# Zeroing only the unused rows of an expert row area, and collecting every second step

### What does this kernel compute?

```python
xn = _layernorm(x, axis=-1)                       # x: (16, 512, 128)
# attention: 16 heads of width 8, one shared key and value head
latent = xn @ Wc_down
q = (latent @ Wq_up).reshape(B, T, 16, 8)
kv = latent @ Wkv_up
k, v = kv[..., :8], kv[..., 8:]
att = einsum('bthd,bsd->bhts', q, k) * scale      # causal, then softmax
y = einsum('bhts,bsd->bthd', softmax(att), v).reshape(B, T, 128) @ Wc_proj
# experts
w = softmax(xn @ Wg + bg)
top_w, top_idx = top_k(w, 2)
top_w = top_w / (top_w.sum(-1, keepdims=True) + 1e-8)
for e in range(8):
    h = gelu(xn @ W1[e] + b1[e], approximate=False)    # 128 -> 512
    out = out + cw[:, e:e+1] * (h @ W2[e] + b2[e])     # cw: top_w at top_idx, else 0
out = layernorm(out) * gamma + beta
return x + y + out
```

### What was edited?

The 13 zeroing DMAs go. When VectorE knows how many rows each expert has, it computes the indices of the rows that no token takes (39 * 512 - 2 * 8192 = 3584 rows, 28 groups of 128), and GpSimd writes zeroes there by 28 indirect DMAs in steps 31 to 33, 10 to a step, in front of the weights' loads; SyncE waits for them before it loads the blocks. `FFN_AT` becomes 34, and `MOE_AT`, which was 34, 36, 39, 41 ... 71, becomes 35, 37, 39 ... 65. SyncE's part of steps 1 to 3 moves behind the front's stores, and its load for step 0 moves up to the third batch of the front. The source of the zeroes shrinks from 1536 to 128 columns. The diff, without declarations and constants:

```diff
@@ -44,8 +44,7 @@
 NBLK = 2 * NB * T // BLK + E - 1
 ROWS = NBLK * BLK
 WROW = 2 * F + D + FC
-ZDMAS = 13
-ZCOLS = ROWS * D // (P * ZDMAS)
+NPAD = (ROWS - 2 * NB * T) // P
 SCALE = 1.0 / float(DH) ** 0.5
 EPS_LN = 1e-5
 EPS_GATE = 1e-8
...
@@ -104,8 +104,10 @@
 PX_AT = (LAG["mx"] + 3, LAG["mx"] + 4)
 SC_FROM = LAG["mx"] + 5
 SC_TILES = 3
-FFN_AT = SC_FROM + -(-NT // SC_TILES) + 2
-MOE_AT = tuple(FFN_AT + 1 + (b * 5) // 2 for b in range(NB))
+PAD_FROM = SC_FROM + -(-NT // SC_TILES)
+PAD_TILES = 10
+FFN_AT = PAD_FROM + -(-NPAD // PAD_TILES)
+MOE_AT = tuple(FFN_AT + 1 + 2 * b for b in range(NB))
 
 
 def at(u, what):
...
@@ -332,6 +336,7 @@
                         sp.wait_ge(s["xb_ps"], j - NX + 1)
                     sp.dma_start(xg[:, j % NX, :], xs_blk[j, :, :]).then_inc(s_xg[j % NX], 16)
 
+                sp.wait_ge(ld["zero"], 16 * NPAD)
                 for k in range(NSC):
                     sp.wait_ge(s_sc[k], SC_DMAS * (NB // NSC))
                 for k in range(NXT):
...
@@ -383,9 +388,9 @@
                 sp.wait_ge(s["xl"], b + 1)
                 sp.dma_start(xhl[b, :, :, :].rearrange("r p t -> p r t"), xt[:, b % NXT, :, :].bitcast(F32))\
                     .then_inc(s_xw[b % NXT], 16)
-                if b in EARLY:
-                    step(EARLY[b])
-            for u in range(len(EARLY), STEPS):
+                if b == 2:
+                    attn_in(0)
+            for u in range(1, STEPS):
                 if u == FFN_AT:
                     experts()
                 step(u)
...
@@ -745,9 +750,6 @@
                 act.wait_ge(s["lg_ps"], (k + 1) * T // (2 * RC) // TT)
                 copy(lv[:, k * T // (2 * RC):(k + 1) * T // (2 * RC), :, :].rearrange("p t r c -> p (t r c)"), ps[:, PS_LG + k, :])\
                     .then_inc(s["lv"], 1)
-            act.wait_ge(s["zt"], 1)
-            for k in range(ZDMAS):
-                act.dma_start(xs_zero[k, :, :], zt[:, :]).then_inc(ld["zero"], 16)
             for u in range(len(EARLY), STEPS):
                 if u == FFN_AT:
                     experts()
...
@@ -817,7 +819,7 @@
                 else a.rearrange("p (j e) -> p j e", e=1).to_broadcast([P, a.shape[1], n])
             rank = all_t(cst[:, C_FIRST:C_FIRST + E])
             held = lambda k, back=0: cnt[:, k, :, PAD - back:PAD - back + NT]
-            blocks, ends, start = (tb8[:, i, :] for i in range(3))
+            blocks, ends, start, rows_of, left, gaps = (tb8[:, i, :] for i in range(6))
 
             def pick(o, top):
 
...
@@ -862,9 +864,22 @@
                     then(dve.tensor_reduce(ends, sums, AX_X, ALU.add))
                     then(dve.tensor_tensor(start, ends, blocks, ALU.subtract))
                     then(dve.tensor_scalar(start, start, float(BLK), None, ALU.mult))
+                    then(dve.tensor_copy(rows_of, total.rearrange("p e a -> p (e a)")))
+                    then(dve.scalar_tensor_tensor(out=left, in0=blocks, scalar=float(BLK), in1=rows_of, op0=ALU.mult,
+                                                  op1=ALU.subtract))
+                    then(dve.tensor_tensor(sums, cst[:, C_UPTO:C_UPTO + E * E].rearrange("p (e m) -> p e m", e=E),
+                                           over(left, 1, E), ALU.mult))
+                    then(dve.tensor_reduce(gaps, sums, AX_X, ALU.add))
+                    past = tbq[:, :].rearrange("p (j e) -> p j e", e=E - 1)
+                    then(dve.tensor_tensor(past, over(cst[:, C_PAD:C_PAD + NPAD], 0, E - 1), over(gaps[:, 0:E - 1], 1, NPAD),
+                                           ALU.is_ge))
+                    then(dve.tensor_tensor(past, past, over(rows_of[:, 1:E], 1, NPAD), ALU.mult))
+                    then(dve.tensor_reduce(tbp[:, :], past, AX_X, ALU.add))
+                    dve.scalar_tensor_tensor(out=pidx[:, :], in0=tbp[:, :], scalar=rows_of[:, 0:1],
+                                             in1=cst[:, C_PAD:C_PAD + NPAD], op0=ALU.add, op1=ALU.add).then_inc(s["pads"], 1)
+                if part == 4:
                     then(dve.tensor_tensor(held(1), held(0, 1),
                                            start.rearrange("p (e a) -> p e a", a=1).to_broadcast([P, E, NT]), ALU.add))
-                if part == 4:
                     dve.wait_ge(s["px_ps"], 2)
                     dve.tensor_tensor(lg[:, :, :], misc.rearrange("p (t e) -> p t e", e=E),
                                       held(1).rearrange("p e t -> p t e"), ALU.add).then_inc(s["pxr"], 1)
...
@@ -1041,12 +1056,19 @@
                 b, i = n // TT, n % TT
                 if n == 0:
                     pool.wait_ge(s["slots"], 1)
-                    pool.wait_ge(ld["zero"], 16 * ZDMAS)
                 if i == 0 and b >= NSC:
                     pool.wait_ge(s_sc[b % NSC], SC_DMAS * (b // NSC))
                 for k in range(2):
                     pool.indirect_dma_start(xs_rows, bass.IndirectOffsetOnAxis(slots[:, n, k:k + 1], 0),
                                             xr[:, b, bass.ts(i, D)], None).then_inc(s_sc[b % NSC], 16)
+
+            def blank(c):
+
+                if c == 0:
+                    pool.wait_ge(s["pads"], 1)
+                    pool.wait_ge(s["zt"], 1)
+                pool.indirect_dma_start(xs_rows, bass.IndirectOffsetOnAxis(pidx[:, c:c + 1], 0), zt[:, :], None)\
+                    .then_inc(ld["zero"], 16)
 
             def weights(j):
 
...
@@ -1111,6 +1133,9 @@
                     if b > 0:
                         pool.wait_ge(s_kpad[(b - 1) % 2], ((b - 1) // 2 + 1) * KEY_DMAS)
                     pool.tensor_tensor(kf[:, :], kvs[:, :], kh[:, :].bitcast(F32), ALU.subtract).then_inc(s["kf"], 1)
+                for c in range(NPAD):
+                    if u == PAD_FROM + c // PAD_TILES:
+                        blank(c)
                 for n in range(NT):
                     if u == SC_FROM + n // SC_TILES:
                         scatter(n)
```

More of the change, by code:

```diff
@@ L67 @@
 C_ROW = C_SPAN + NBLK
-C_END = C_ROW + 1
+C_PAD = C_ROW + 1
+C_END = C_PAD + NPAD
 R_MAX = 3 * DH
@@ L147, in build @@
         widx = sb("widx", [P, NBLK], U32)
+        pidx = sb("pidx", [P, NPAD], U32)
+        zt = sb("zt", [P, D])
         vv = sb("vv", [P, NT, 32])
@@ L189, in build @@
         ones = R("ones", [2, T], F32R)
-        zt = R("zt", [P, ZCOLS])
         stats = R("stats", [P, 2, TT, 6])
@@ L206, in build @@
         rk = R("rk", [P, NT])
-        tb8 = R("tb8", [P, 3, E])
+        tb8 = R("tb8", [P, 6, E])
         tb128 = R("tb128", [P, E * NFULL])
@@ L211, in build @@
         tbw = R("tbw", [P, NBLK * (E - 1)])
+        tbp = R("tbp", [P, NPAD])
+        tbq = R("tbq", [P, NPAD * (E - 1)])
         scope_r.close()
@@ L248, in build @@
                  "stat", "mv", "veps", "rstd", "xn", "xT_ps", "xh", "xc", "xl", "lg_ps", "lv", "lt", "rexp", "sq", "sel",
-                 "px_ps", "pxr", "slots", "plan", "gate",
+                 "px_ps", "pxr", "slots", "pads", "plan", "gate",
                  "kv_ps", "kh", "kvs", "kf", "q_ps", "qh", "qr", "qs", "mx_ps", "mx", "nm1",
@@ L266, in build @@
         xs_rows = xs.rearrange("u (c d) -> (u c) d", c=BC)
-        xs_zero = xs.rearrange("(k p u) f -> k p (u f)", k=ZDMAS, p=P)
         xs_blk = xs.rearrange("(j p) f -> j p f", p=P)
@@ L1184 @@
     const[:, C_ROW] = row
+    const[:, C_PAD:C_PAD + NPAD] = row[:, None] + P * _np.arange(NPAD)[None, :]
     w2 = _np.asarray(inputs["L0_ffn_W2"]).reshape(E, FC, P, D).transpose(0, 2, 1, 3).reshape(E, P, F)
```

### What does the profiler show before the change?

How to read it: one execution, slowest core, us unless ns; L and a number is a source line. 1 busy time by engine, 2 the same in 40 slices (tenths; PEclk the granted TensorE clock), 3 DMA queues, 4 the chain that set the end, 5 groups by cost and what they waited for, 6 DMA issues and landing times. The chain is left out here.

```text
span 1201.3 us, 21990 instructions
## 1 busy us (share of the span) xinstructions
PE 1074.4 (89%) x7147; PEld 705.5 (59%) x7147; DVE 703.3 (59%) x2962; ACT 647.7 (54%) x1274; POOL 517.4 (43%) x520
## 2 busy tenths in 40 slices
PE   4757789999999999999999999997989899989970
PEld 4734446566666667777777776564656555555540
DVE  7647787777777721111111127876887877877821
ACT  3314457767666743333333347665676677665750
POOL 8621045765765411111111104645554655544545
PEclk9997899999999999999999999998999999998985
DMA  8464011211211144444444414020110111110111
GB/s 241 169 254 172 19 31 60 75 51 54 75 53 51 62 181 150 149 150 150 150 149 150 152 69 132 20 62 26 56 44 22 60 34 49 55 29 24 33 40 35
DMA packets 68672, 106.22 MB, mean 88 GB/s; under 512 B 10880, under 2 KB 37952, under 8 KB 68560
## 3 DMA queue, kind: packets, MB, share of 16 engines
q1 hardware_dynamic: 52880, 54.73, 14.5%
q0 software_dynamic: 13808, 39.88, 9.8%
q10 hardware_dynamic: 1872, 10.22, 2.1%
HBM read 59.14 MB, written 41.42 MB: 84 GB/s over the span
## 5 line engine op out<-in xcount | busy, mean ns | idle before, releaser
L933 DVE CUSTOM_DVE_ANT_0 masked<-later,ps 128x128 bf16<-128x128 f32 (+3 forms) x1024 | 445.4, 483 | 142.8 <-PE ps L507 137.0
L675 ACT ACTIVATE pp<-ps 128x512 f32<-128x512 f32 (+1 forms) x704 | 371.8, 560 | 239.6 <-PE ps L537 236.1
L507 PE MATMUL ps<-kpad,qs 128*128 128x512 f32 (+1 forms) x704 | 316.3, 452 | 56.4 <-DVE nm L933 30.5
L523 PE MATMUL ps<-qs,kpad 128*128 128x512 f32 (+3 forms) x1024 | 279.0, 324 | 4.0 <-DMA qs<-ms 2.7
L507 PEld LDWEIGHTS ps<-kpad,qs 128*128 128x128 f32 x704 | 136.5, 194 | 196.7 <-issue 82.1
L661 ACT ACTIVATE hb<-ps,wt 128x512 f32<-128x512 f32 x156 | 106.7, 687 | 174.1 <-PE ps L459 169.6
L523 PEld LDWEIGHTS ps<-qs,kpad 128*128 128x128 f32 x1024 | 186.2, 192 | 21.0 <-ACT pp L675 4.4
L548 PE MATMUL ps<-pp,vv 128*32 128x512 f32 (+3 forms) x2048 | 193.1, 450 | 1.0 <-ACT pp L675 1.0
L1106 POOL TENSOR_TENSOR qs<-qr,qh 128x512 fp32r<-128x512 f32 x64 | 82.0, 1282 | 213.1 <-ACT qr L640 147.7
L537 PE MATMUL ps<-causal_t,ident_b 128*128 128x128 bf16 (+2 forms) x704 | 158.3, 255 | 0.0
L469 PE MATMUL ps<-wt,hb 128*128 128x128 f32 x1248 | 145.6, 275 | 0.0
(11 more groups left out here) (122 smaller groups left out, 1048.3 us busy)
## 6 DMA issues: line engine op xcount, KB each, us to landing
xs<-zt ACTq DMA_DIRECT2D x13, 768.0 KB, 9.3
xg<-xs SPq DMA_DIRECT2D x39, 256.0 KB, 2.8
xs<-yo SPq DMA_DIRECT2D x39, 256.0 KB, 2.0
xr<-in_L_attn_x_dram SPq DMA_DIRECT2D x32, 256.0 KB, 5.2
xhl<-xt SPq DMA_DIRECT2D x16, 512.0 KB, 2.9
xa<-xhl SPq DMA_DIRECT2D x16, 512.0 KB, 3.7
qs<-ms SPq DMA_DIRECT2D x512, 2.0 KB
out_dram<-xr SPq DMA_DIRECT2D x16, 256.0 KB, 2.3
```

Source lines behind the costliest of these rows:

```text
L507: pe.matmul(o, qs[:, n_mx % 4, bass.ts(i, P)], kpad[:, kb, g0:g0 + gn, 0:cols], start=True, stop=True, skip_group_check=True).then_inc(s[" ...
L523: pe.matmul(o[:, h, :], kpad[:, kb, g0 + h, bass.ts(i, P)], qs[:, n_ex % 4, i * P:T], start=(h == 0), stop=False, skip_group_check=True)
L675: act.activation(pp_tile(i)[:, g0:g0 + gn, :], ps[:, PS_EX + w % RING, 0:gn * cols].rearrange("p (g c) -> p g c", g=gn), ACT.Exp, scale=SC ...
L933: r = dve.tensor_tensor_reduce(out=masked[:, w % RING, part], in0=later[:, T - cols:T], in1=ps[:, PS_MX + w % RING, part], scale=-1.0, sca ...
```

### How fast was the old version?

| what | before |
|---|---|
| median of 3 runs | 1210.89 us (1206.53 to 1210.96) |
| the profiled execution's own time | 1203.39 us |
| its span | 1201.3 us |
| TensorE busy (PE) | 1074.4 us, 89% |
| VectorE busy (DVE) | 703.3 us, 59% |
| ScalarE busy (ACT) | 647.7 us, 54% |
| GpSimd busy (POOL) | 517.4 us, 43% |
| mean granted TensorE clock | 0.965 |
| bytes moved by DMA | 106.22 MB |
| zeroing of `xs`, 13 DMAs on ScalarE's queue | 768.0 KB each |
| PE busy in 270 to 410 us (attention alone) | 140.00 of 140.00 us |
| PE busy in 430 to 670 us (experts) | 240.00 of 240.00 us |
| PE busy in 900 to 1000 us (attention and collecting) | 91.56 of 100.00 us |
| PE busy in 1160 to 1180 us | 6.41 of 20.00 us |
| PE busy in 1180 us to the end | 0.00 us |

### What was expected?

It took GpSimd's in-order queue, which feeds TensorE its q, as the bound where the change acts. Terms +33 +17 +2 -30 -5 = +17 us on the median of 1210.89 us gave 1228 us, range 1207 to 1242.

### Did it help?

The edit cost 3.1% of the run time.

| | before | after |
|---|---|---|
| median | 1208.71 us (4 runs) | 1245.89 us (4 runs) |
| ratio, 95% interval | | 1.0306 (1.0269 to 1.0343) |
| the profiled execution | 1203.39 us | 1246.99 us |
| its span | 1201.3 us | 1245.2 us |
| mean granted TensorE clock | 0.965 | 0.95 |

The kernel became slower by 37 us. Its forecast was 1228 us, from a median of 1210.89 us; the direction is right, and the time lies 4 us above the range. The trace of the kernel before is of one of its quicker executions (1203.39 us), so the two spans differ by more, 43.9 us, than the medians do.

The account below looks back on a forecast made before the run.

Parts of the forecast that it names:

- The collecting: Steps behind the experts: seven collections meet the keys' subtraction on odd steps, 74 us of loss instead of 40, about +33 us.
- The zeroing by index: Entry to the experts: zeroing issues fill GpSimd ahead of weights and rows, +17 us; TensorE may lose full clock, +2 us.
- The tail: After TensorE's last product: the last batch is closed long before, only an addition and a store follow, -30 us.
- The front: First steps: ScalarE's queue loses 13 zeroing issues (15.30 us), mostly hidden by routing; keys some 2 us later; -5 us net.
- The way to the other side: Whole kernel: odd-step collecting costs no more per batch, zeroes keep pace better, tail decides, about 1193 us; faster 0.14.

### Why was the prediction right in direction and too small?

**The main cause** of the slower kernel is the order of GpSimd's queue in the steps that collect. Every collection now stands on an odd step, and in every fourth step GpSimd also subtracts for the keys, first waiting about 4 us for ScalarE's copies; closing, eight collections and the next q stand behind that, and TensorE can't start its next step without that q: seven times it waits 5.67 us for it, before twice. With nothing but the keys' subtraction moved behind the collecting, the kernel went from 1245.89 to 1206.53 us. That is 39.4 us, as much as the whole change had cost (37.2): what the change wins elsewhere then pays for what else it costs. With the collections moved to even steps instead, as dense as changed, it went to 1199.46 us. So it is not the density: there GpSimd and the DMA engines were busier, and the granted clock was 0.98 against 0.93.

**The collecting, forecast +33 us: right mechanism, too small. This is the step that failed.** The prediction named this coincidence of keys, closing and collecting, and counted seven such steps at some 7.5 us each, 74 us of loss in the phase from the first q behind the experts to the last q, instead of 40. Against plain steps of 11.05 us the phase lost 40.8 us before (394.4 less 32 times 11.05), as read, and 96.5 after (450.1 less the same): 55.7 us more. What it left out altogether is a wait: it looked at what each step costs by the old trace, and not at which waits the new `MOE_AT` turns on. A condition in the code compares the step of a batch's closing with that of its attention; by it the closing of batch 13 in step 63 now waits for an addition of step 64, 12.19 us in the trace. With that bound moved by one step alone the phase took 437.5 us, 12.6 less, and the kernel 1234.41, 11.5 less and inside the range. The rest of the miss, some 10 us, is size: the seven pairs of steps with the keys lost 57.5 us where seven times 7.5 is 52.5, and the other steps more than the forecast left for them as well. With the keys moved behind the collecting the phase took 39.8 us less (410.3). If that and the 12.6 us add, they make 52.4 of the 55.7; no run has both. The kernel before pays two of the seven waits itself, so it might gain from the same move; that is not shown.

**The zeroing by index, forecast +17 +2 us: right in its sum, partly by luck.** The prediction had 28 zeroing issues fill GpSimd ahead of the experts' first weights and rows. Measured at the entry: 20.6 us, with a single wait of TensorE for the first rows of 18.1 us. Its granted clock was 0.59 in the stretch of 435 to 460 us, in which it was busy for 6.01 of 25 us, so for most of it at the lower of its levels, 1.2 GHz:

```profile
435.00:460.00 25.00, 6.01 (x18) 3.32 (x15) 3.84 (x5) 2.10 (x4) 13.61 (x14) 0.59 0.45 160
```

The experts' first products, up to the end of the first 16 with the weights, took 11.3 us there (453.28 to 464.53) and 9.0 before (422.74 to 431.74), which is the forecast's 2 us. But not all of the entry's cost is the zeroing's. With the old zeroing put back and the experts still at step 34, 11.8 us of it went and 8.8 stayed, since the shift sets the weights' loads behind a keys' subtraction (TensorE waits 5.3 us for the weights and then loses 3.1 at the lower clock). The prediction ascribed the whole to the zeroing issues, which cost less than it said, and had no term for the shift; that the two misses made up for each other is luck.

**The tail, forecast -30 us: right.** TensorE's last product now ends 3.5 us before the span does instead of 31.5, 28 us won; from the last q to the end it is 33.3 us.

**The front, forecast -5 us: wrong.** The prediction let ScalarE's queue be free of the 13 zeroing issues, and took off that what the routing hides and some 2 us for keys that come later behind SyncE's stores. ScalarE's queue is free as forecast, and q of step 4 starts 10.16 us earlier. By step 11 nothing is left of it (+1.04 us in this trace, -0.7 in that of the kernel with only the closing's bound moved). In 80 to 100 us VectorE, which does the routing, was busy for 18.58 of 20.00 us, where before it was 13.22 of 20: it had been idle in the time that was won, but the work behind it stayed as long. From 120 to 270 us the granted clock was 0.95 and before 0.98. That the zeroing's removal does help here is seen in the kernel with the old zeroing put back, whose q of step 11 is 5.1 us later than the changed kernel's; something in the rest of the change took those 5 us back. One thing that bears on it stands in the traces: the first keys' stores on SyncE's queue are issued at 72.59 us, behind the front's last stores, where before they were issued at 58.19, and TensorE waits for them,

```profile
72.59 3.10 SPq L373 DMA_DIRECT2D kpad<-kf  x4
77.25 1.62 PE L512 MATMUL ps<-kpad,qs 128*128 128x512 f32 x3 [2.79 <-DMA kpad<-kf]
```

2.79 us here, 6.69 with the old zeroing put back, and before not at all. Whether this makes up the 5 us no run shows; the cause stays open.

**The range** reached to 1242. The sum of the forecast terms was +17 us, that of the measured ones 1.0 + 20.6 + 55.7 - 33.3 = 44.0 us of span; the collecting's 23 us, the front's 6 and the entry's 2 make up the difference, less 3 us of the tail. The way to the other side that the prediction named, that denser collecting costs no more per batch, failed on odd steps; on even steps the kernel came near to it, with 1199.46 us for its 1193.

The Trainium skill's page Perfetto Trace Analysis, section "Optimization Strategy", advises to find the gaps on the engine in question and ask which instruction ends each. Here that led straight to the cause: of TensorE's waits the one for GpSimd's q grew from 22.9 to 53.6 us. The same page, section "Identifying the Most-Contended Engine", calls the engine with the highest occupancy the most contended one (for TensorE it goes by other measures) and says to optimise it first. By occupancy GpSimd would have come last here: it was busy for 44% of the span, the least of the four compute engines, and yet moving one of its instructions took 39.4 us off.

### What carries over to other kernels?

On an engine that works in order, ask of each instruction what stands behind it and who needs that. One that waits for a late producer, set ahead of long work with a needed result behind it, costs its wait each time. Set last here, the keys cost nothing more: a pair of steps with them took 24.42 us, and a pair of the changed kernel without them 24.34. When a schedule's spacing changes, list which kinds of work now fall into one step, and go through every condition that compares steps (here `attn_first`, by which a batch's closing waits for its attention's addition): a bound that was never met may now be, and it can make one engine wait for another's next step.

### What did the runs show that was not expected?

Collecting a batch in every second step is nearly free if it misses the keys' steps: on even steps the 32 steps took 401.9 us with 15 batches collected in them, against 394.4 with 13 in the kernel before. The granted clock went with the stalls: in 800 to 1100 us it was 0.93 with TensorE busy for 257.56 us of 300 in the changed kernel, and 0.98 with 274.76 with the collections on even steps. And the old spacing, put back on its own, saved 4.6 us only, since with the experts one step later its last collections stand one step later against the attention, and the tail grew by 10.6 us over before's.
